# Sixteen-head value products in fp32r with split probabilities, and values spread in one pass, in a four-layer attention and expert kernel

## The diff under test

- The probabilities are kept as a high part in fp32r (ScalarE takes the exponential twice, once into an fp32r buffer and once into an fp32 buffer) and a low part, their difference, made on GpSimd or VectorE by a plan.
- The values are split into a high and a low part by VectorE, and both stand as columns of the stationary matrix: 66 to 128 columns in place of 72. One fp32 product of a unit becomes two fp32r products (high and low probabilities); each piece 0 has a third one, of 66 columns.
- The value matrix is spread with fp32r matmuls into one bank in one pass; VectorE masks it into place with seven instructions in place of three, after two that split the values.
- The sums over pieces have 128 rows in place of 72; `norm` adds the low and the high part and has six or seven instructions in place of two or three.
- GpSimd's work of the attention blocks is placed in the slots: normalisation of a batch in steps, splits of expert weights, and the low probabilities. The second half of `wh` and `wl` now holds probabilities during attention, so some expert weights are split only after the last value product. Three probability buffers rotate in place of four.

```diff
 softmax(u), ScalarE
-    a.activation(pT[u % 4][r, :], bank(2 + u % 2)[r, :], ACT.Exp).then_inc(p_ready, 1)
+    a.activation(ph[u % RP][r, :], bank(2 + u % 2)[r, :], ACT.Exp)
+    a.activation(pf[u % 4][r, :], bank(2 + u % 2)[r, :], ACT.Exp).then_inc(p_ready, 1)
 prob_low(u), GpSimd or VectorE
+    g.tensor_tensor(out=pl[u % RP][r, :], in0=pf[u % 4][r, :], in1=ph[u % RP][r, :].bitcast(f32),
+                    op=ALU.subtract).then_inc(low_pool, 1)
 values(u), TensorE
-    pe.wait_ge(p_ready, UL * l + u + 1)
+    pe.wait_ge(*lows_done(l, u))
...
-    mm(bank(4 + p)[0:PH * VC, :], vx[b % 2][r, i, p, :, :].rearrange("r h c -> r (h c)"), pT[u % 4][r, :],
-       start=(i == 0), stop=(i == NPC - 1)).then_inc(pv_done, 1)
+    r, c = slice(0, PIECES[i][1]), VX_COLS[i]
+    vals = vx[b % 2][r, p, VX_AT[i]:VX_AT[i] + c]
+    dst = bank(4 + p)[0:c, :]
+    mm(dst, vals, ph[u % RP][r, :], start=(i == NPC - 1), stop=False)
+    if i == 0:
+        mm(bank(4 + p)[0:66, :], vx[b % 2][r, p, VX_LOW:VX_LOW + 66], ph[u % RP][r, :], start=False, stop=False)
+    mm(dst, vals, pl[u % RP][r, :], start=False, stop=(i == 0)).then_inc(pv_done, 1)
 spread_values(b), TensorE
-    dst = use6(vx_ready, 2 * (B * l + b) + 1)
-    for i in range(4):
-        at = PIECES[i][0] % KC
-        ins = mm(dst[:, i * P:(i + 1) * P], spreadp[:, at:at + P], vall[:, l, b * D:(b + 1) * D],
-                 start=True, stop=True)
+    dst = use6(vx_ready, B * l + b + 1)
+    pe.wait_ge(vsrc_ready, B * l + b + 1)
+    for i in range(NPC):
+        at, h, n = PIECES[i][0] % KC, FIRST_HEAD[i], HEADS_IN[i]
+        ins = mm(dst[:, SPREAD_AT[i]:SPREAD_AT[i] + 2 * VH * n], spreadr[:, at:at + P],
+                 vsrc[:, h:h + n].rearrange("k h p c -> k (h p c)"), start=True, stop=True)
     ins.then_inc(vx_ps, 1)
-def spread_last_values(b):
-    dst = use6(vx_ready, 2 * (B * l + b) + 2)
-    at = PIECES[4][0] % KC
-    mm(dst[:, 0:P], spreadp[:, at:at + P], vall[:, l, b * D:(b + 1) * D], start=True, stop=True
-       ).then_inc(vx_ps, 1)
 norm(bp), VectorE
-    st.link(v.reciprocal(r3, o4[:, :, :, HD:VC].rearrange("p t h c -> p t (h c)")))
...
-    v.tensor_tensor(dst, o4[:, :, :, 0:HD], bcast(r3, HD, 3), ALU.mult).then_inc(o_used, 1)
+    low_high = o3[:, :, VC:P].rearrange("p t (h c) -> p t h c", c=VH)
+    v.tensor_copy(dst[:, :, 0], o3[:, :, 0:HD])
+    st.link(v.tensor_copy(dst[:, :, 1:PH], low_high[:, :, :, 0:HD]))
+    v.reciprocal(r3, o3[:, :, HD:P:VH])
+    st.link(v.tensor_tensor(dst[:, :, 1:PH], low_high[:, :, :, HD:2 * HD], dst[:, :, 1:PH], ALU.add))
...
+    v.tensor_tensor(dst, dst, bcast(r3, HD, 3), ALU.mult).then_inc(o_used, 1)
 attention(l), GpSimd
+    for n in range(PRO + 1, NATT + 2):
+        u = n - PRO - 1
+        if u < UL and low_on_pool(l, u):
+            prob_low(l, u)
+        for what, b in PPLAN[l].get(n, []):
...
 after an attention, GpSimd
-    for e in range(f.U):
-        split(f, e)
-    for b in range(NB):
-        enter(f.index, b)
+    attention(l)
+    if l:
+        split(f, 1)
+    enter(f.index, 3)
+    if l == 2:
+        split(f, 2)
```

More of the change, by code:

```diff
@@ L17 @@
 VC = HD + 1
+VH = 2 * HD + 1
 NP = 2
@@ L23 @@
 KPW = 2 * GW + GAP
+FIRST_HEAD = [start // KC for start, width in PIECES]
+HEADS_IN = [(start + width - 1) // KC - start // KC + 1 for start, width in PIECES]
+SPREAD_AT = [2 * VH * sum(HEADS_IN[:i]) for i in range(NPC)]
+VX_AT = [0, 281, 341, 170, 34]
+VX_COLS = [P, 66, 77, 111, P]
+VX_LOW, VX_WIDE = 162, 418
+RP = 3
 UB = NP * NPC
@@ L134, in build @@
         wraw = late_part(3072)
+        aw_at = place_at[0]
         aw = late_part(11 * P)
+        vx_at = place_at[0]
+        late_part(3 * VX_WIDE)
+        vx1_at = aw_at + 4 * P
+        vx = [w3late[:, vx_at:vx_at + 2 * VX_WIDE].rearrange("r (p n) -> r p n", p=NP),
+              w3late[:, vx1_at:2 * (vx_at + 2 * VX_WIDE) - vx1_at].rearrange("r (p n) -> r p n", p=NP)[:, :, 0:VX_WIDE]]
+        vsrc = w3late[0:KC, aw_at:aw_at + H * VH].rearrange("k (h p c) -> k h p c", h=PH, p=NP)
+        spreadr = late_part(3 * KC, w3late)[0:KC, :]
         wqh = late_part(3 * P, w3late)
@@ L152, in build @@
         kst = kb.rearrange("r (b p n) -> r b p n", b=B, p=NP)
-        vx = [late_part(NPC * H * VC).rearrange("r (i p h c) -> r i p h c", i=NPC, p=NP, h=PH) for s in range(2)]
         maskT = late_part(B * S // 2).bitcast(bf16)[0:KC, :].rearrange("k (b q) -> k b q", b=B)
@@ L173, in build @@
         m2u = shared[:, 6016:6016 + TB * KC // 4].bitcast(u8).rearrange("p (t k) -> p t k", k=KC)
-        pT = [shared[:, s * S:(s + 1) * S] for s in range(4)]
+        pf = [shared[:, s * S:(s + 1) * S] for s in range(4)]
         onorm = shared[:, 8 * S:9 * S]
@@ L183, in build @@
         wl = sb("wl", [P, 3072], f32r)
+        ph = [wh[:, 1536 + s * S:1536 + (s + 1) * S] for s in range(RP)]
+        pl = [wl[:, 1536 + s * S:1536 + (s + 1) * S] for s in range(RP)]
         kf = wraw[:, 2560:2560 + B * KC]
@@ L488, in build, with pool_plan, piece_of, low_on_pool @@
         APLAN = [attention_plan(l) for l in range(3)]
+        def pool_plan(l):
+            plan = {}
+            for b in range(B - 1):
+                at = PRO + UB * b + (16 if l == 1 else 17)
+                place(plan, at, ("root", b))
+                place(plan, at + 1, ("center", b))
+                place(plan, at + (1 if b == 2 else 2), ("scale", b))
+                if l == 0:
+                    place(plan, at + (2 if b == 2 else 3), ("again", b))
+            if l == 0:
+                for b in range(B):
+                    place(plan, PRO + 1 + b, ("bo", b))
+                place(plan, PRO + 5, ("context", 0))
+                for e, at in enumerate((34, 39, 42)):
+                    place(plan, at, ("hi", e))
+                    place(plan, at, ("lo", e))
+            else:
+                place(plan, PRO + 3, ("hi", 0))
+                place(plan, PRO + 5, ("lo", 0))
+            return plan
+        PPLAN = [pool_plan(l) for l in range(3)]
+        def piece_of(u):
+            return NPC - 1 - u % NPC
+        def low_on_pool(l, u):
+            return not PPLAN[l].get(u + PRO + 1) and not PPLAN[l].get(u + PRO) and (l or u > 8)
+        lows_pool = sum(bool(low_on_pool(l, u)) for l in range(3) for u in range(UL))
+        lows_dve = 3 * UL - lows_pool
+        def lows_done(l, u):
+            on_pool = low_on_pool(l, u)
+            n = sum(bool(low_on_pool(m, w)) == bool(on_pool) for m in range(l + 1) for w in range(UL) if (m, w) <= (l, u))
+            return (low_pool if on_pool else low_dve), n
         LEFT = {0: ("back", 3), 3: ("x", 2), 9: ("x", 3)}
@@ L688, in feed @@
                 early = 0 if f.route is None else 2
-                for e in range(f.U, 2 * f.U):
+                first = 1 if f.route == 1 else f.U
+                for e in range(f.U, f.U + first):
                     load_weights(f, e)
@@ L698, in feed @@
                         spread_routes(f, b)
+                for e in range(f.U + first, 2 * f.U):
+                    load_weights(f, e)
                 for e in range(f.U, f.E):
@@ L826, in _ @@
             g.memset(spreadp, 0.0)
+            g.memset(w3late[:, vx_at:vx_at + 3 * VX_WIDE].bitcast(f32), 0.0)
             g.memset(tops[:], 0.0)
@@ L868, in head_rows @@
                         ins = g.tensor_copy(kst[96:P, b, :, at:at + GW], spread_heads[:, :, s, :])
[L869 to L872, removed]
                 ins.then_inc(consts, 1)
+                pool.wait_ge(consts, 2)
             def rsqrt(dst, var, v, h, t, half):
@@ L883, in rsqrt, with enter_root @@
                 st.link(g.tensor_tensor(dst, dst, t, ALU.mult))
-            def enter(n, b):
+            def enter_root(n, b):
                 c = tiles(b)
@@ L889, in enter, with enter_center, enter_scale, again @@
                 rsqrt(rstd[:, c], mv[:, c, 1], vpe[:, c], nhv[:, c], rtmp[:, c], nhalf[:, c])
+            def enter_center(n, b):
+                st.link(g.tensor_tensor(out=xn[:, tiles(b), :], in0=x[:, tiles(b), :], in1=bcast(mv[:, tiles(b), 0], D, 2),
+                                        op=ALU.subtract))
+            def enter_scale(n, b):
+                g.tensor_tensor(out=xn[:, tiles(b), :], in0=xn[:, tiles(b), :], in1=bcast(rstd[:, tiles(b)], D, 2),
+                                op=ALU.mult).then_inc(xn_ready, 1)
+            def again(b):
+                c = tiles(b)
+                st.link(g.tensor_tensor(vpe[:, c], mv[:, c, 1], rstd[:, c], ALU.mult))
+                st.link(g.tensor_tensor(vpe[:, c], vpe[:, c], rstd[:, c], ALU.mult))
+                rsqrt(rstd2[:, c], vpe[:, c], vpe[:, c], nhv[:, c], rtmp[:, c], nhalf[:, c])
+            def enter_again(b):
+                again(b)
+                g.tensor_copy(rstd2[:, tiles(b)], rstd2[:, tiles(b)]).then_inc(r2_ready, 1)
+            def enter(n, b):
+                c = tiles(b)
+                enter_root(n, b)
                 if n == 7:
```

(145 more changed lines are left out.)

47 lines of the change are left out of this document (19 added, 28 removed).

## The program it belongs to

```python
x = x + L0_xattn(layernorm(x), ctx, ctx, mask0, ...)
x = x + L0_ffn(layernorm(x), ...)                # 8 experts, top 2
x = x + L1_xattn(layernorm(x), ctx, mask1, ...)
x = x + L1_ffn(layernorm(x), ...)                # 8 gated experts, all
x = x + L2_xattn(ctx, layernorm(x), ctx, mask2, ...)
x = x + L2_ffn(layernorm(x), ...)                # shared and 8 routed experts
x = x + L3_xattn(ctx, layernorm(x), ...)         # 8 heads of 128
x = x + L3_ffn(x, ...)                           # 8 gated experts, top 2

# one attention of layers 0 to 2 (before its output projection, where it has one)
scores = einsum('bhqd,bhkd->bhqk', q, k) / sqrt(8), masked
attn = softmax(scores, axis=-1)
ctx = einsum('bhqk,bhkd->bhqd', attn, v)
```

## The kernel as it stood

| what | value |
|---|---|
| time, median of 3 runs | 1569.83 us (1568.11 to 1574.49) |
| span of the profiled execution | 1565.0 us, mean granted TensorE clock 0.947 |
| TensorE busy (PE) | 1385.4 us, 89% |
| VectorE busy (DVE) | 1015.1 us, 65% |
| ScalarE busy (ACT) | 855.8 us, 55% |
| GpSimd busy (POOL) | 535.6 us, 34% |
| value products, line L2253 | 125.5 us in 240 records |
| share of the chain that ended last | PE 68%, DVE 13%, POOL 7%, issue 6%, ACT 3% |

### Its profile

The page is one execution under the profiler, slowest core; times in us unless marked ns, Lnnn a source line. Parts: engine busy times, 40 slices in busy tenths (PEclk is TensorE's granted clock), DMA queues, the critical chain, the costliest instruction groups (busy, mean ns, idle before and its releaser), DMA issues.

```text
span 1565.0 us, 21899 instructions
## 1 busy us (share of the span) xinstructions
PE 1385.4 (89%) x7201; PEld 1094.3 (70%) x7201; DVE 1015.1 (65%) x2067; ACT 855.8 (55%) x1607; POOL 535.6 (34%) x833
## 2 busy tenths in 40 slices
PE   4889898798999999889999997779999989885993
PEld 3655666454888888655578886568888878765993
DVE  4535688755676666845466776567777878755673
ACT  2434676355555555434577775456666656543662
POOL 7533241513053324331202103242333343332564
PEclk9789899899999999989999999889999999986997
DMA  5130241122622323311113100120000000133973
GB/s 156 32 93 2 68 135 68 41 81 82 176 100 102 106 97 121 101 41 62 42 41 122 54 1 1 58 104 1 1 5 12 1 16 1 39 139 101 381 274 88
DMA packets 67423, 123.13 MB, mean 79 GB/s; under 512 B 8297, under 2 KB 43937, under 8 KB 66032
## 3 DMA queue, kind: packets, MB, share of 16 engines
q1 hardware_dynamic: 40639, 104.83, 19.8%
q10 hardware_dynamic: 24176, 12.44, 2.9%
q0 software_dynamic: 2496, 4.47, 0.8%
HBM read 82.61 MB, written 29.16 MB: 71 GB/s over the span
## 4 chain that ended last, share of the span: by engine, by line
PE 68%; DVE 13%; POOL 7%; issue 6%; ACT 3%; DMA 2%; SPq 0%; ACTq 0%; POOLq 0%; DVEq 0%
PE psum L2008 12%; PE psum L2010 11%; PE psum L2009 11%; PE psum L2253 5%; PE psum L2393 4%; PE psum L2395 4%; PE psum L2394 4%; PE psum L2488 3%; PE psum L2206 2%; PE psum L2207 2%; POOL slots_dram L960 2%; PE psum L2033 1%; POOL rstd L879 1%; PE psum L2237 1%; DVE topneg L1685 1%
## 5 line engine op out<-in xcount | busy, mean ns | idle before, releaser
L1811 DVE TENSOR_TENSOR hhl<-psum,hhl 128x512 fp32r<-128x512 f32 x336 | 230.1, 687 | 83.5 <-ACT hhl L1275 81.4
L1275 ACT ACTIVATE hhl<-psum 128x512 fp32r<-128x512 f32 x336 | 199.3, 594 | 3.4 <-DVE psum L1807 3.2
L2008 PE MATMUL psum<-xh,wl 128*128 128x512 f32 x464 | 190.0, 409 | 3.2 <-DVE hhl L1811 2.5
L2009 PE MATMUL psum<-xl,wh 128*128 128x512 f32 x464 | 185.0, 399 | 0.0
L2010 PE MATMUL psum<-xh,wh 128*128 128x512 f32 x464 | 184.7, 398 | 0.0
L1052 POOL TENSOR_SCALAR shared<-shared,xstat 128x589 f32<-128x589 f32 x128 | 97.4, 762 | 224.4 <-DVE xstat L1903 223.6
L1265 ACT ACTIVATE psum<-psum 128x512 f32<-128x512 f32 x208 | 121.6, 585 | 67.9 <-PE psum L2010 66.7
L1347 ACT ACTIVATE hhl<-psum 128x512 fp32r<-128x512 f32 (+1 forms) x160 | 95.3, 596 | 109.0 <-PE psum L2488 106.9
L1807 DVE TENSOR_TENSOR psum<-act_out,psum 128x512 f32<-128x512 f32 x128 | 89.0, 696 | 85.5 <-PE psum L2010 78.6
L1685 DVE TENSOR_REDUCE topneg<-psum 128x8 f32<-128x616 f32 x96 | 76.1, 797 | 104.5 <-PE psum L2207 103.8
L1263 ACT ACTIVATE act_out<-psum 128x512 f32<-128x512 f32 x128 | 76.5, 599 | 122.1 <-PE psum L2010 121.6
(11 more groups left out here) (394 smaller groups left out, 3580.4 us busy)
## 6 DMA issues: line engine op xcount, KB each, us to landing
w3late<-w_dram SPq DMA_DIRECT2D x24, 768.0 KB
abkb<-w_dram SPq DMA_DIRECT2D x18, 768.0 KB
w_dram<-shared SPq DMA_DIRECT2D x16, 768.0 KB, 5.8
shared<-comb_dram SPq DMA_DIRECT2D x10, 1024.0 KB, 4.6
slots_dram<-late ACTq DMA_DIRECT2D x1, 9792.0 KB, 36.6
shared<-comb_dram SPq DMA_DIRECT2D x24, 256.0 KB
late<-in_f_dram SPq DMA_DIRECT2D x8, 768.0 KB, 5.5
shared<-in_f_dram SPq DMA_DIRECT2D x8, 768.0 KB, 7.9
```

What stands on the lines that cost most here:

```text
L1275: a.activation(hh[k % 4], h_bank(f, k), ACT.Copy).then_inc(f.hh_done, 1)
L1811: v.tensor_tensor(hl[k % 4], h_bank(f, k), hh[k % 4].bitcast(f32), ALU.subtract).then_inc(f.h_ready, 1)
L2008: mm(dst, ll, rh, start=start, stop=False)
L2009: mm(dst, lh, rl, start=False, stop=False)
```

## Timing with the edit

Run time went up by 2.7%.

The kernel became slower: 1612.22 us (median of 4 runs, 1611.19 to 1617.72) against 1568.97 us before (median of 4), a ratio of 1.0266 with a 95% interval of 1.0231 to 1.0301. That is 43 us more, where 17 us less were forecast.

The account below looks back on a forecast made before the run. The prediction took TensorE as close to the limit in the attention of layers 0 to 2, sharing it with the score-reduction loop. Gains of 12 + 11 less 6 us added made 17 us less: 1553 us, range 1535 to 1577.

Parts of the forecast that it names:

- 12 us for cheaper products: Attention, layers 0 to 2: 0.30 us less for each of 120 value products, 36 us; a third counted, 12 us.
- 11 us for one spreading in place of two: Value spreading: one pass drops a VectorE wait of about 1.44 us, 12 times, 17 us; two thirds counted, 11 us.
- 6 us of added cost: Attention: second exponential, longer normalisation, masking, some low probabilities on VectorE ahead of its reductions, wider transposes; 6 us together.
- The product's price: Value product on TensorE: 0.81 us before; fp32r passes of 0.23 us each, 2.2 of them 0.51 us.
- the reduction of the scores shares the limit: Layer 1's slots with scores: product and score reduction end together, so nearly nothing of the cheaper product comes through.
- ScalarE would limit the last batch of each layer: Last batch of each attention layer: ScalarE sets the limit, so cheaper products gain little there; part of counting a third.
- The strongest way to the other side: VectorE's new instructions delay score-loop reductions, two exponentials make ScalarE limit last batches, gains lost: 1588 us; slower chance 0.18.

## Afterwards

### Why the prediction was wrong

The prediction was 1553 us from 12 us for cheaper products, 11 us for one spreading in place of two, and 6 us of added cost; the kernel took 1612 us. The step that failed is the added cost, "longer normalisation, masking and some low probabilities on VectorE ahead of its reductions; wider transposes", taken as 6 us.

The main cause of the loss is the 120 subtractions that make the low probabilities, 57 on VectorE and 63 on GpSimd. Without them and TensorE's wait for them the kernel took 1571.2 us in place of 1612.2, a ratio to the kernel before of 1.0004 in place of 1.0266: 41 us. The prediction had no term for their number: 57 x 0.69 us is 39 us of VectorE and 63 x 1.30 us is 82 us of GpSimd, in stages where TensorE was idle only 15 us of 276. It is the engines' time that costs, more than TensorE's direct wait for each low part: with that wait put off and all subtractions still made the kernel took 1606.6 us, some 7 us better by the ratios, give or take 8. In VectorE's fixed order a subtraction stands ahead of the reduction that lets the next scores go, and GpSimd's instructions stretch VectorE's. Leaving out VectorE's half gave back 20 us, GpSimd's half 28 us.

The second failed term is normalisation, five VectorE instructions in place of two (in layer 1 six in place of three; the section on the change counts six or seven). With one exponential and no subtractions, shortening it to three or four, with the last multiplications reading PSUM, gave 14 us (1566.7 to 1552.7 us). It stands between the last value product of a half batch and the turning of the output, so its length is waited for: TensorE's wait there fell from 17.4 to 9.8 us.

A third cost stood in no term. From the last value product of an attention to the first second-layer product of its feed-forward, the three layers took 23 us before the change and take 36 us after it, and 33 to 36 us in every kernel tried, with and without subtractions. In layers 0 and 2 VectorE now chooses the experts behind the last value product and ahead of the last normalisation, and in part of this time the granted clock is at its lower level. Which of the two counts for how much was not tried.

The gain of 11 us for one spreading in place of two was too high by its reading: it took the dropped wait as 0.68 + 0.76 us, twelve times 1.44, but a value product ran through most of that time (354.13 to 355.15 in layer 1). TensorE's matmuls stood idle there for 0.46 us, and for 6.7 us in all twelve; the single spreading still waits 2.8 us for VectorE.

The product's price was right at the 2.4 GHz level: 0.47 us for two passes where 0.46 was priced, and 0.81 us before. At the 1.2 GHz level, in which part of the attention now runs, two passes took 0.98 us. The reasoning that the reduction of the scores shares the limit was right too, and it is what should have warned: whatever is put on VectorE ahead of a reduction moves the scores. With subtractions, the second exponential and the long normalisation all left out, the kernel took 1552.7 us, ratio 0.9892, or 17 us less than before. That this is the forecast 1553 us is chance: it is the time without the work that the forecast priced too low. Its three attentions are 28 us shorter than before the change (249 against 276 us), and 11 of these are lost behind them. The gains of products and spreading were not tried apart; as the second spreading's wait was 6.7 us, most should be the products', which is inferred.

That ScalarE would limit the last batch of each layer did not show: with the subtractions left out, 57 us of ScalarE's work went with the second exponential and the time fell by 3 us by the ratios, within the intervals. The strongest way to the other side, VectorE's new instructions delaying reductions, was the true one in kind; at 1588 us its size was short. It counted neither the number of the subtractions nor GpSimd's share in them, and GpSimd's instructions lengthen VectorE's.

The clock made it worse by an amount that no run separates. The granted clock in the attentions of layers 0, 1 and 2 fell from 0.91, 0.97 and 0.97 to 0.83, 0.84 and 0.94, with TensorE idle for 61 us of 306 in place of 15 of 276, and was back at 0.89, 0.97 and 0.97 without the subtractions (idle 37 us of 261). Where the first feed-forward begins, behind a wait of TensorE of 4.6 us, matmuls start 0.43 us apart at 181 to 185 us (the 1.2 GHz level) that start 0.23 us apart in the kernel before (2.4 GHz).

### What to carry to other kernels

A split into high and low parts is bought with instructions on the vector engines: count them all, times their length, and lay them beside those engines' slack in that stage before counting what TensorE saves. An engine that is half idle can have no room to give if it works in a fixed order and its output is waited for in every slot. Work moved from VectorE to GpSimd is not all off VectorE: a VectorE instruction with two SBUF operands can be held beside it, here for up to 2.5 us (3.23 us in place of 0.69).

### What the runs showed of the hardware

GpSimd's instructions hold VectorE's up, which the prediction's sum had not allowed for. VectorE's subtraction of two SBUF operands takes 0.69 us (the median of 57). One took 3.23 us beside a GpSimd instruction of 3.76 us, ending 0.55 us after it; another took 2.00 us beside one of 1.48 us, ending 0.54 us after it. The reduction from PSUM beside the 3.76 us instruction kept its 0.79 us. The last multiplication of the normalisation read PSUM before the change and took 0.42 to 0.43 us in each of seven cases in layer 2 (L1709); with two SBUF operands after it, seven there took 0.955 us in the mean, while the shortest in the kernel still took 0.42 us (in the changed kernel's groups of VectorE in layer 2; busy us, mean ns, idle before):

```profile
L1853 DVE TENSOR_TENSOR shared<-shared,rden 128x256 f32<-128x256 f32 x7 | 6.7, 955 | 0.2
```

The Trainium skill, page "SBUF — State Buffer", section "Who interferes with whom", says that a VectorE instruction with two SBUF inputs contends with a GpSimd instruction that reads SBUF, that one with at most one SBUF input, outside VectorE's 2-port modes, does not, and that the one that comes second is blocked and not merely slowed. The trace agrees: 3.23 us against 0.69 for two SBUF inputs, and 0.79 us unchanged for the reduction from PSUM.
